# The slots of a mixture-of-experts router: one-hot patterns with the token tile innermost, made by VectorE and ScalarE

## The chip, the cores and the metric

The kernel runs on one core of a Trainium2 chip. A core has five engines, each with its own instruction stream: TensorE (PE in the profile, with its weight loads as PEld), VectorE (DVE), ScalarE (ACT), GpSimd (POOL) and SyncE (SP, which only issues transfers). They work on a memory of 128 partitions (SBUF) and on TensorE's accumulators (PSUM), and wait for each other through semaphores. The metric is the device time of one execution of the whole program, in microseconds (us), as the median of several runs.

## The reference, cut to what matters

Two layers, each an attention and a feed-forward part with layer norms, over 2048 tokens of width 256. The part in question is the last one, a mixture of 64 experts of which each token takes six:

```
logits = x @ gate_w.T                       # 2048 tokens, 64 experts
scores = softmax(logits)
topk_w, topk_ids = top_k(scores, 6)
topk_w = topk_w / sum(topk_w)
comb[token, topk_ids] += topk_w             # 2048 x 64, six entries per row
g, u = split(x @ w_gate_up[e])              # for every expert e, width 176
routed = sum over e of (silu(g) * u * comb[:, e]) @ w_down[e]
shared = (silu(sg) * su) @ ws_down          # one more network for all tokens, width 352
y = x + routed + shared
```

## The kernel before, in words

The program is a sequence of stages with a barrier of all engines between them: constants, `project_qkv`, `attention` and `mlp` of layer 0, `project_qkv` and `attention` of layer 1, then `route`, `experts` and `add_parts`. A stage starts on every engine only when the one before it has ended on every engine.

`route` (line 1284 on) works out which token goes to which expert. The 2048 tokens lie as NTT = 16 tiles of 128: partition p of tile i holds token 128 i + p. The 12288 choices (TOP = 6 per token) get a slot each; 128 slots are one tile of the expert stage, and there are NTILE = 159 such tiles. A choice k of a token thus has a tile number (0 to 158) and a cell number in it (0 to 127), the arrays `tile_i` and `cell_i` of 128 partitions x 16 token tiles x 8. The stage has to turn this table around: for every slot, which token sits there. That is done by matrix products. For choice k and token tile i two patterns are made, both with one row per token: `at_cell[:, k, i, :]`, 128 columns, which holds the token's number plus 1 in the column of its cell and 0 elsewhere, and `at_tile[:, k, i, :]`, 159 columns, which holds 1 in the column of its tile and 0 elsewhere. TensorE adds up the 16 products of choice k in PSUM (`turn_back(k)`, L1541 to L1549; `at_cell` is the stationary operand, loaded into the array, and `at_tile` the moving one), and the result, 128 x 159, holds the token numbers at their slots.

Three engines make the patterns, each in its own program order:

- VectorE makes all `at_cell`: `mark_cells(k)` (L1585), 16 operations per choice, each over 128 columns, comparing the row 0..127 with the token's cell and multiplying by its number. Between the choices stand other steps: `mul(1, m)` (L1574), which multiplies the two halves of the shared network, and the copies of `owner` (L1673, L1674).
- GpSimd makes `at_tile` of the choices 0, 2 and 4 (L1411 to L1417), 16 operations of 159 columns each, with nothing else to do in this time.
- ScalarE makes `at_tile` of the choices 1, 3 and 5: `mark_tiles(k, h)` (L1443), for each half of the token tiles 8 operations for the distance of the column from the tile number, and one over the whole half that turns distance 0 into 1 and all others into 0. Between these stand `gate(1, m)` (the activation of the shared network) and `take(1)` (L1432): four copies of shared results out of the two PSUM buffers `ps_t`, for which TensorE's `down(1)` (L1499) waits before it writes the third and fourth result.

TensorE runs `gate_up(1, 1)`, `gate_up(1, 2)`, `turn_owner()`, `down(1)` and then `turn_back(0)` to `turn_back(5)`, in this order. VectorE then adds up the six results: `fold(0)` to `fold(2)` after `turn_back(2)`, `fold(3)` to `fold(5)` after `turn_back(5)` (L1590), and ends the stage with `target` and `source` (L1681 to L1686), the two tables with which GpSimd's gathers and scatters start in the next stage.

Of the kernel before, what the change touches and what calls it, by code (L numbers as in the profile page):

```python
# [26 lines left out]
NTT = T // P  # L27
# [55 lines left out]
def wait(eng, sem, n):  # L83

    if not isinstance(n, int) or n > 0:
        eng.wait_ge(sem, n)
# [11 lines left out]
class NormStats:  # L98
# [1130 lines left out]
TOP = 6  # L1229
# [5 lines left out]
NTILE = (T * TOP - NE) // P + NE  # L1235
# [7 lines left out]
EARLY = 2  # L1243
SHAPED = 9

# [23 lines left out]
def route(nc, tag, x_sb, rows, ident, ident_bf, gate_w, ws_gate_up, ws_down, rows_dram, plan, source, target, shared):  # L1269
# [3 lines left out]
    half = NTT // 2  # L1273
    full = [P, NTT, NE]
    with ExitStack() as ctx:
        s = Scope(nc, ctx, tag)
# [17 lines left out]
        tiles_until = s.sbuf("tiles_until", [NE, NE], BF16)  # L1294
        one = s.sbuf("one", [P, 1])
        count = s.sbuf("count", [NE, P], I32)
        tiles_i = s.sbuf("tiles_i", [NE, P], I32)
        tiles = s.sbuf("tiles", [NE, P], BF16)
        iota_t = s.sbuf("iota_t", [P, 2])
        iota_a = s.sbuf("iota_a", [P, NTILE], F16)  # L1300
        iota_b = s.sbuf("iota_b", [P, P], F16)
        token = s.sbuf("token", [P, NTT])
        until = s.sbuf("until", [P, NE])
        passed = s.sbuf("passed", [P, 2, NE])
# [5 lines left out]
        tile_i = s.sbuf("tile_i", [P, NTT, 8], I32)  # L1310
        cell_i = s.sbuf("cell_i", [P, NTT, 8], I32)
        tile_f = s.sbuf("tile_f", [P, NTT, 8])
        tile_neg = s.sbuf("tile_neg", [P, NTT, 8])
        cell_f = s.sbuf("cell_f", [P, NTT, 8])
        distance = [s.sbuf(f"distance{z}", [P, half, NTILE], F16) for z in range(2)]
        at_tile = s.sbuf("at_tile", [P, TOP, NTT, NTILE], F16)
        at_cell = s.sbuf("at_cell", [P, TOP, NTT, P], F16)
        choice = s.sbuf("choice", [P, NTILE])
# [16 lines left out]
        shaped = s.sem("shaped")  # L1335
# [20 lines left out]
        taken = s.sem("taken")  # L1356
        split_done = s.sem("split_done")
        cells_set = s.sem("cells_set")
        distances_set = s.sem("distances_set")
        pool_tiles_set = s.sem("pool_tiles_set")  # L1360
        tiles_set = s.sem("tiles_set")
        turned_back = s.sem("turned_back")
        block = ctx.enter_context(nc.Block())

        def on_pool(k):

            return k % 2 == 0

        def ps_place(k):
            return ps_a[:, k // 3, (k % 3) * NTILE:(k % 3 + 1) * NTILE]  # L1370
# [14 lines left out]
        def _(pool):  # L1385
            pool.memset(ones[:, :], 1.0).then_inc(ones_set, 1)
            pool.memset(sizes_p[:, :], float(P)).then_inc(ones_set, 1)
            pool.memset(one[:, :], 1.0).then_inc(shaped, 1)
            pool.iota(plan.numbers[:, :], pattern=[[1, NE]], base=0, channel_multiplier=0,
# [3 lines left out]
                               pattern=[[1, P]], channel_multiplier=-1).then_inc(shaped, 1)  # L1393
# [5 lines left out]
                      allow_small_or_imprecise_dtypes=True).then_inc(shaped, 1)  # L1399
            pool.iota(iota_a[:, :], pattern=[[1, NTILE]], base=0, channel_multiplier=0,  # L1400
                      allow_small_or_imprecise_dtypes=True).then_inc(shaped, 1)
            pool.iota(iota_b[:, :], pattern=[[1, P]], base=0, channel_multiplier=0,
                      allow_small_or_imprecise_dtypes=True).then_inc(shaped, 1)
# [6 lines left out]
                .then_inc(rows_set, 1)  # L1410
            pool.wait_ge(split_done, 1)  # L1411
            for k in range(TOP):
                if on_pool(k):
                    for i in range(NTT):
                        ins = pool.tensor_scalar(at_tile[:, k, i, :], iota_a[:, :], tile_f[:, i, k:k + 1], None,
                                                 ALU.is_equal)
                    ins.then_inc(pool_tiles_set, 1)  # L1417

        @block.scalar
        def _(act):  # L1420
# [21 lines left out]
            act.activation(exps[:, :, :], shifted[:, :, :], ACT.Exp).then_inc(exps_done, 1)  # L1442
            def mark_tiles(k, h):  # L1443
                n = k // 2 * 2 + h
                if n == 0:
                    act.wait_ge(split_done, 2)
                wait(act, tiles_set, n - 1)
                for i in range(half):
                    ins = act.activation(distance[h][:, i, :], iota_a[:, :], ACT.Abs,
                                         bias=tile_neg[:, h * half + i, k:k + 1])  # L1450
                ins.then_inc(distances_set, 1)
                act.wait_ge(distances_set, n + 1)
                act.activation(at_tile[:, k, h * half:(h + 1) * half, :], distance[h][:, :, :], ACT.Relu,
                               bias=one[:, :], scale=-1.0).then_inc(tiles_set, 1)

# [4 lines left out]
            take(0)  # L1460
            gate(1, 1)
            mark_tiles(1, 0)
            gate(1, 2)
            mark_tiles(1, 1)
            take(1)
            for k in (3, 5):
                for h in range(2):
                    mark_tiles(k, h)

        @block.tensor  # L1470
        def _(pe):
# [70 lines left out]
            def turn_back(k):  # L1542
                pe.wait_ge(cells_set, k + 1)
                pe.wait_ge(pool_tiles_set if on_pool(k) else tiles_set,
                           (1 if on_pool(k) else 2) * (k // 2 + 1))
                for i in range(NTT):
                    ins = pe.matmul(ps_place(k), at_cell[:, k, i, :], at_tile[:, k, i, :],
                                    start=i == 0, stop=i == NTT - 1)
                ins.then_inc(turned_back, 1)  # L1549
# [25 lines left out]
        def _(dve):  # L1575
# [8 lines left out]

            def mark_cells(k):  # L1585

                for i in range(NTT):
                    ins = dve.tensor_scalar(at_cell[:, k, i, :], iota_b[:, :], cell_f[:, i, k:k + 1],
                                            token[:, i:i + 1], ALU.is_equal, ALU.mult)
                ins.then_inc(cells_set, 1)  # L1590

# [55 lines left out]
            for i in range(NTT):  # L1647
# [6 lines left out]
            dve.drain()  # L1654
            dve.tensor_copy(tile_f[:, :, :], tile_i[:, :, :]).then_inc(split_done, 1)
            dve.tensor_scalar(tile_neg[:, :, :], tile_i[:, :, :], -1.0, None, ALU.mult).then_inc(split_done, 1)
            dve.tensor_copy(cell_f[:, :, :], cell_i[:, :, :])
            mul(1, 0)
# [7 lines left out]
                              ALU.min).then_inc(owned, 1)  # L1666
            mark_cells(0)
            mul(1, 1)
            mul(1, 2)
            mark_cells(1)  # L1670
            mark_cells(2)
# [3 lines left out]
            mark_cells(3)  # L1675
            mark_cells(4)
            mark_cells(5)
            for k in range(TOP):
# [493 lines left out]
```

## Time and profile before

| what | us |
|---|---|
| median of three runs | 1392.05 (1390.01 to 1392.78) |
| the profiled execution, its own time | 1395.51 |
| its span in the trace | 1393.8 |
| the stage `route` in the trace | 832.0 to 911.3 |
| the first transfer of the stage `experts` | 911.55 |

Over the span PE is busy 90%, DVE 55%, ACT 32%, POOL 36%. The shares are means over stages with different limits; the stage `route` is read by itself. The granted clock of TensorE stands at 1.00 for 2.4 GHz and 0.50 for 1.2 GHz.

### The profile page before, as it was taken

To read this page: it belongs to the slowest core of one execution; us is meant where nothing else is said; L and a number is where in the kernel's file an instruction comes from. 1 tells how busy PE (TensorE), PEld (TensorE's weight loads), DVE (VectorE), ACT (ScalarE), POOL (GpSimd) and SP (SyncE) were. 2 spreads that over 40 slices of the span, in tenths; PEclk is the share of its full clock that TensorE was granted. 3 is DMA by queue.
4 is the path that set the end of the run, shared out by engine and by line. 5 is a ranking of instruction groups with operands and counts; after the bars stand their busy time and mean duration, and the time that the engine had idled before them with its cause. 6 is when DMAs were issued, how large, how long until landed. Compare 5 with 4: busy or idle time off the path is not lost. (4 is left out here: it accounts for less than half of the span.)

```text
span 1393.8 us, 21357 instructions
## 1 busy us (share of the span) xinstructions
PE 1253.9 (90%) x6241; PEld 882.5 (63%) x6241; DVE 772.9 (55%) x2026; ACT 451.0 (32%) x889; POOL 494.9 (36%) x594
## 2 busy tenths in 40 slices
PE   5879998988999999969799979669999999999975
PEld 3545555657888888846455546447777777777743
DVE  6658777846634343356445536735555555555556
ACT  2215554456523232222234422712222222222210
POOL 7003332343200000020300001857777777777720
PEclk9959999999999999989899989879999999999988
DMA  8798665601000000027543202076677666743248
GB/s 277 222 211 120 98 94 80 95 10 47 15 0 1 1 1 1 1 68 246 178 116 104 57 25 85 1 237 209 205 208 217 201 194 202 209 130 83 51 155 267
DMA packets 107295, 164.51 MB, mean 118 GB/s; under 512 B 24295, under 2 KB 56923, under 8 KB 107200
## 3 DMA queue, kind: packets, MB, share of 16 engines
q1 hardware_dynamic: 89824, 122.49, 33.5%
q0 software_dynamic: 15264, 38.69, 9.7%
q10 hardware_dynamic: 2112, 2.10, 0.4%
q8 instruction: 56, 0.92, 0.3%
q14 instruction: 39, 0.32, 0.1%
HBM read 122.43 MB, written 48.69 MB: 123 GB/s over the span
## 5 line engine op out<-in xcount | busy, mean ns | idle before, releaser
L1809 PE MATMUL experts_ps_gu<-experts_wgu,experts_xt 128*128 x636 | 227.3, 480 | 2.2 <-ACT experts_xt L1855 2.2
L941 DVE TENSOR_REDUCE att_mx<-att_ps 128x1 f32<-128x512 f32 (+3 forms) x240 | 151.8, 652 | 91.9 <-PE att_ps L739 53.3
L739 PE MATMUL att_ps<-stacks_ks,stacks_qs 96*128 96x512 f32 (+4 forms) x384 | 156.8, 476 | 31.0 <-PEq L165 16.4
L1938 POOL DMA_INDIRECT y_parts<-experts_y,moe_target x159 | 163.2, 1026 | 56.9 <-issue 35.7
L1932 POOL DMA_INDIRECT experts_x<-x_rows,moe_source x159 | 155.4, 978 | 58.3 <-issue 46.4
L1855 ACT ACTIVATE experts_xt<-experts_ps_x 128x256 f32<-128x256 f32 x159 | 61.1, 384 | 333.1 <-PE experts_ps_x L1798 327.2
L875 ACT ACTIVATE att_pt<-att_ps 128x1024 f32<-128x1024 f32 (+3 forms) x160 | 121.8, 764 | 135.1 <-PE att_ps L761 134.4
L1829 PE MATMUL experts_ps_y<-experts_wd,experts_ht 96*128 x636 | 163.7, 379 | 0.9 <-DVE experts_ht L1886 0.9
L1809 PEld LDWEIGHTS experts_ps_gu<-experts_wgu,experts_xt 128*128 128x128 f32 x636 | 108.7, 191 | 68.9 <-issue 35.7
L1886 DVE COPY experts_ht<-experts_ps_h 96x256 f32<-96x256 f32 x159 | 66.9, 421 | 120.8 <-PE experts_ps_h L1819 119.9
L739 PEld LDWEIGHTS att_ps<-stacks_ks,stacks_qs 96*128 96x128 f32 (+1 forms) x384 | 80.2, 214 | 83.0 <-issue 43.7
L1829 PEld LDWEIGHTS experts_ps_y<-experts_wd,experts_ht 96*128 96x128 f32 x636 | 109.5, 192 | 9.9 <-issue 1.3
L761 PE MATMUL att_ps<-stacks_qs,stacks_ks 128*128 128x512 f32 (+3 forms) x384 | 111.3, 387 | 3.3 <-DMA stacks_qs<-att_neg_t 2.9
L775 PE MATMUL att_ps_o<-att_pt,stacks_vs 128*32 128x512 f32 (+4 forms) x640 | 113.3, 476 | 0.1
L700 POOL TENSOR_SCALAR_AFFINE_SELECT att_pt<-att_pt 128x256 f32<-128x256 f32 x128 | 54.6, 428 | 160.8 <-ACT att_pt L875 160.8
L1192 PE MATMUL mlp_ps_gu<-mlp_xt,dense_high 128*128 128x512 f32 x256 | 102.5, 400 | 1.5 <-DVE mlp_xt_low L1102 1.5
L1115 DVE TENSOR_TENSOR mlp_inner<-mlp_gs,mlp_ps_gu 128x512 f32<-128x512 f32 x64 | 43.9, 687 | 104.2 <-PE mlp_ps_gu L1192 97.8
L1192 PE MATMUL mlp_ps_gu<-mlp_xt,dense_low 128*128 128x512 f32 x256 | 101.5, 396 | 0.0
L1192 PE MATMUL mlp_ps_gu<-mlp_xt_low,dense_high 128*128 128x512 f32 x256 | 101.2, 395 | 0.0
L1878 DVE TENSOR_TENSOR experts_hid<-experts_gs,experts_ps_gu 128x176 f32<-128x176 f32 x159 | 53.8, 338 | 69.8 <-ACT experts_gs L1863 69.8
L235 POOL MEMSET stacks_values<- 128x2048 f32 (+1 forms) x2 | 2.8, 1394 | 248.0 <-POOLq L2120 247.5
L761 PEld LDWEIGHTS att_ps<-stacks_qs,stacks_ks 128*128 128x128 f32 x384 | 65.0, 200 | 25.9 <-issue 8.5
(224 smaller groups left out, 2234.2 us busy)
## 6 DMA issues: line engine op xcount, KB each, us to landing
experts_wgu<-L_ffn_w_gate_up SPq DMA_DIRECT2D x64, 352.0 KB, 3.5
stacks_qs<-q_parts SPq DMA_DIRECT2D x112, 128.0 KB, 3.4
stacks_ks<-k_parts SPq DMA_DIRECT2D x112, 128.0 KB, 4.2
experts_wd<-L_ffn_w_down SPq DMA_DIRECT2D x64, 192.0 KB, 4.3
combine_got<-y_parts SPq DMA_DIRECT2D x24, 512.0 KB, 8.9
v<-stacks_values SPq DMA_DIRECT2D x4, 1024.0 KB, 6.7
stacks_vs<-v SPq DMA_DIRECT2D x16, 256.0 KB
dense_words<-codes SPq DMA_DIRECT2D x3, 1024.0 KB, 10.0
```

The source lines that it names most:

```text
L739: ins = pe.matmul(out, qs[a][z][0:rows_a, h, i * P:(i + 1) * P], ks[a][z][0:rows_a, h, 0:width(i)], start=a == 0, stop=a == last_part and ...
L761: ins = pe.matmul(out, ks[a][z][:, h, jj * P:(jj + 1) * P], qs[a][z][:, h, off(jj):S], start=a == 0, stop=a == last_part)
L775: ins = pe.matmul(ps_o[h * pitch:(h + 1) * pitch, off(j):S], vs[z][:, j, h * pitch:(h + 1) * pitch], pt[:, j * hu + h, 0:S - off(j)], star ...
L875: act.activation(pt[:, 2 * n:2 * n + 2, 0:cols], ps_2[:, n % 2, :, 0:cols], ACT.Exp, scale=scale).then_inc(exp_done, 1)
L941: dve.tensor_reduce(mx[:, hs[0]:hs[-1] + 1, i], ps_1[:, (u.n * ng + g) % 2, 0:len(hs) * width(i)] .rearrange("p (h w) -> p h w", h=len(hs) ...
L1192: ins = pe.matmul(ps_gu[:, bank, :], a, b, start=j == 0, stop=j == len(products) - 1)
L1809: ins = pe.matmul(ps_gu[:, u.bank, 0:2 * FE], xt[:, u.bank, k, :], at_place(wgu, u, k), start=k == 0, stop=k == KD - 1)
L1829: ins = pe.matmul(ps_y[:, u.bank, 0:D], ht[u.c % 2][:, k, :], at_place(wd, u, k), start=k == 0, stop=k == 1)
L1855: act.activation(xt[:, u.bank, :, :], ps_x[:, 0:KD * P].rearrange("p (k t) -> p k t", k=KD), ACT.Copy)\
L1886: dve.tensor_copy(ht[u.c % 2][:, :, :], ps_h[0:FPAD, 0:2 * P].rearrange("p (k t) -> p k t", k=2))\
L1932: pool.indirect_dma_start(out=x[z][:, :], out_offset=None, in_=rows_dram[:, :], in_offset=bass.IndirectOffsetOnAxis(ap=source[:, n:n + 1], ...
L1938: pool.indirect_dma_start(out=parts_dram[:, :], out_offset=bass.IndirectOffsetOnAxis(ap=target[:, n:n + 1], axis=0), in_=y[n % L][:, :], i ...
```

## The change

The patterns get another layout: the token tile becomes the innermost index. `at_cell` was [128, 6, 16, 128] and becomes [128, 6, 128, 16]; `at_tile` was [128, 6, 16, 159] and becomes [128, 6, 159, 16], still of 16-bit numbers. A constant `numbers` [128, 159, 16] holds the column number, repeated 16 times. VectorE then compares a whole choice in one operation (`mark(k)`): `in_cell`, 128 x 16 = 2048 elements per partition, and `at_tile`, 159 x 16 = 2544. The multiplication by the token number is a step of its own: for the choices 0, 2 and 4 one more operation of VectorE over 2048 elements, for 1, 3 and 5 sixteen operations of ScalarE, one per token tile (`number_cells(k)`), which read and write every sixteenth 16-bit element, a step of 32 bytes. GpSimd and the distances of ScalarE go. TensorE reads both operands of `turn_back` with the same step of 32 bytes.

```diff
-        iota_a = s.sbuf("iota_a", [P, NTILE], F16)
-        iota_b = s.sbuf("iota_b", [P, P], F16)
+        numbers = s.sbuf("numbers", [P, NTILE, NTT], F16)
...
-        at_tile = s.sbuf("at_tile", [P, TOP, NTT, NTILE], F16)
-        at_cell = s.sbuf("at_cell", [P, TOP, NTT, P], F16)
+        tile_half = s.sbuf("tile_half", [P, TOP, NTT], F16)
+        cell_half = s.sbuf("cell_half", [P, TOP, NTT], F16)
+        in_cell = s.sbuf("in_cell", [P, TOP, P, NTT], F16)
+        at_tile = s.sbuf("at_tile", [P, TOP, NTILE, NTT], F16)
+        at_cell = s.sbuf("at_cell", [P, TOP, P, NTT], F16)
...
-        def on_pool(k):
+        def on_scalar(k):
 
-            return k % 2 == 0
+            return k % 2 == 1
...
-            pool.iota(iota_a[:, :], pattern=[[1, NTILE]], base=0, channel_multiplier=0,
+            pool.iota(numbers[:, :, :], pattern=[[1, NTILE], [0, NTT]], base=0, channel_multiplier=0,
...
-            pool.wait_ge(split_done, 1)
-            for k in range(TOP):
-                if on_pool(k):
-                    for i in range(NTT):
-                        ins = pool.tensor_scalar(at_tile[:, k, i, :], iota_a[:, :], tile_f[:, i, k:k + 1], None,
-                                                 ALU.is_equal)
-                    ins.then_inc(pool_tiles_set, 1)
...
-            def mark_tiles(k, h):
...
+            def number_cells(k):
+                act.wait_ge(in_cells_set, k // 2 + 1)
+                for i in range(NTT):
+                    ins = act.activation(at_cell[:, k, :, i], in_cell[:, k, :, i], ACT.Copy, scale=token[:, i:i + 1])
+                ins.then_inc(act_cells_set, 1)
...
             gate(1, 1)
-            mark_tiles(1, 0)
             gate(1, 2)
-            mark_tiles(1, 1)
+            number_cells(1)
             take(1)
-            for k in (3, 5):
-                for h in range(2):
-                    mark_tiles(k, h)
+            number_cells(3)
+            number_cells(5)
...
             def turn_back(k):
-                pe.wait_ge(cells_set, k + 1)
-                pe.wait_ge(pool_tiles_set if on_pool(k) else tiles_set,
-                           (1 if on_pool(k) else 2) * (k // 2 + 1))
+                pe.wait_ge(tiles_set, k + 1)
+                pe.wait_ge(act_cells_set if on_scalar(k) else cells_set, k // 2 + 1)
                 for i in range(NTT):
-                    ins = pe.matmul(ps_place(k), at_cell[:, k, i, :], at_tile[:, k, i, :],
+                    ins = pe.matmul(ps_place(k), at_cell[:, k, :, i], at_tile[:, k, :, i],
                                     start=i == 0, stop=i == NTT - 1)
...
-            def mark_cells(k):
-
-                for i in range(NTT):
-                    ins = dve.tensor_scalar(at_cell[:, k, i, :], iota_b[:, :], cell_f[:, i, k:k + 1],
-                                            token[:, i:i + 1], ALU.is_equal, ALU.mult)
-                ins.then_inc(cells_set, 1)
+            def mark(k):
+
+                tiles_of, cells_of = (x[:, k, :].unsqueeze(1) for x in (tile_half, cell_half))
+                ins = dve.tensor_tensor(in_cell[:, k, :, :], numbers[:, 0:P, :], cells_of.to_broadcast([P, P, NTT]),
+                                        ALU.is_equal)
+                if on_scalar(k):
+                    ins.then_inc(in_cells_set, 1)
+                dve.tensor_tensor(at_tile[:, k, :, :], numbers[:, :, :], tiles_of.to_broadcast([P, NTILE, NTT]),
+                                  ALU.is_equal).then_inc(tiles_set, 1)
+                if not on_scalar(k):
+                    dve.drain()
+                    dve.tensor_tensor(at_cell[:, k, :, :], in_cell[:, k, :, :],
+                                      token_half[:, :].unsqueeze(1).to_broadcast([P, P, NTT]), ALU.mult)\
+                        .then_inc(cells_set, 1)
...
-            dve.tensor_copy(tile_f[:, :, :], tile_i[:, :, :]).then_inc(split_done, 1)
-            dve.tensor_scalar(tile_neg[:, :, :], tile_i[:, :, :], -1.0, None, ALU.mult).then_inc(split_done, 1)
-            dve.tensor_copy(cell_f[:, :, :], cell_i[:, :, :])
+            dve.tensor_copy(tile_half[:, :, :], tile_i[:, :, 0:TOP].rearrange("p i k -> p k i"))
+            dve.tensor_copy(cell_half[:, :, :], cell_i[:, :, 0:TOP].rearrange("p i k -> p k i"))
```

VectorE's program order in the second half of `route`, before (`route_tile_owner` is the table for `turn_owner`, `route_inner` the products of `mul(1, 1)` and `mul(1, 2)`, `moe_owner` the copy after `turn_owner`, `route_place` the first fold):

```order
L1665 TENSOR_SCALAR route_tile_owner<-route_first 128x256
L1588 TENSOR_SCALAR route_at_cell<-route_iota_b,route_cell_f,route_token 128x128 x16
L1582 TENSOR_TENSOR route_inner<-route_gs,route_ps_u 128x512
L1582 TENSOR_TENSOR route_inner<-route_gs,route_ps_u 96x512
L1588 TENSOR_SCALAR route_at_cell<-route_iota_b,route_cell_f,route_token 128x128 x32
L1673 COPY moe_owner<-route_ps_a 128x159
L1674 TENSOR_SCALAR moe_order<-route_ps_a 128x159
L1588 TENSOR_SCALAR route_at_cell<-route_iota_b,route_cell_f,route_token 128x128 x48
L1596 COPY route_place<-route_ps_a 128x159
```

The same place after the change, as far as the owner copy:

```order
L1651 TENSOR_SCALAR route_tile_owner<-route_first 128x256
L1567 TENSOR_TENSOR route_in_cell<-route_numbers,route_cell_half 128x2048
L1571 TENSOR_TENSOR route_at_tile<-route_numbers,route_tile_half 128x2544
L1575 TENSOR_TENSOR route_at_cell<-route_in_cell,route_token_half 128x2048
L1561 TENSOR_TENSOR route_inner<-route_gs,route_ps_u 128x512
L1561 TENSOR_TENSOR route_inner<-route_gs,route_ps_u 96x512
L1567 TENSOR_TENSOR route_in_cell<-route_numbers,route_cell_half 128x2048
L1571 TENSOR_TENSOR route_at_tile<-route_numbers,route_tile_half 128x2544
L1567 TENSOR_TENSOR route_in_cell<-route_numbers,route_cell_half 128x2048
L1571 TENSOR_TENSOR route_at_tile<-route_numbers,route_tile_half 128x2544
L1575 TENSOR_TENSOR route_at_cell<-route_in_cell,route_token_half 128x2048
L1659 COPY moe_owner<-route_ps_a 128x159
```

Sixteen short operations per choice became two (odd choices) or three (even ones), and the tile patterns of all six choices now stand on VectorE.

ScalarE's order from the second activation of the shared network's token chunk 1, before (`route_gs` is the activation, `route_distance` and `route_at_tile` the two steps of `mark_tiles`, `shared_out` the copies of `take(1)`):

```order
L1430 ACTIVATE route_gs<-route_ps_g 128x512
L1449 ACTIVATE route_distance<-route_iota_a,route_tile_neg 128x159 x8
L1453 ACTIVATE route_at_tile<-route_distance,route_one 128x1272
L1430 ACTIVATE route_gs<-route_ps_g 96x512
L1449 ACTIVATE route_distance<-route_iota_a,route_tile_neg 128x159 x8
L1453 ACTIVATE route_at_tile<-route_distance,route_one 128x1272
L1436 ACTIVATE shared_out<-route_ps_t 128x256 x4
L1449 ACTIVATE route_distance<-route_iota_a,route_tile_neg 128x159 x8
```

The same place after the change:

```order
L1419 ACTIVATE route_gs<-route_ps_g 128x512
L1419 ACTIVATE route_gs<-route_ps_g 96x512
L1435 ACTIVATE route_at_cell<-route_in_cell,route_token 128x128 x16
L1425 ACTIVATE shared_out<-route_ps_t 128x256 x4
L1435 ACTIVATE route_at_cell<-route_in_cell,route_token 128x128 x32
```

Nothing of the patterns stands between the two activations any more; ahead of the four copies stand the sixteen multiplications of choice 1 in one run, and they wait for VectorE's `in_cell` of choice 1.

## Rows read from the trace of the kernel before

**Rows 1.** The page's head.

```profile
span 1393.8 us, 21357 instructions
```

**Rows 2.** Waits of TensorE, 862 to 912: waited for, total us, times, longest.

```profile
PE route_ps_a L1547 <- POOL route_at_tile L1415: 9.4, 2, 6.4
PE route_ps_a L1547 <- ACT route_at_tile L1453: 1.9, 1, 1.9
```

**Rows 3.** Timeline 860 to 930: start, us from first start to last end, engine, what.

```profile
859.64 1.90 POOL L1409 TENSOR_TENSOR all_rows<-route_chosen,route_row 128x1024 f32<-128x1024 f32 x1 [25.91 <-DVE route_row L1633]
...
867.33 34.94 POOL L1415 TENSOR_SCALAR route_at_tile<-route_iota_a,route_tile_f 128x159 f16<-128x159 f16 x48 [5.79 <-DVE route_tile_f L1655]
...
869.05 3.91 DVE L1588 TENSOR_SCALAR route_at_cell<-route_iota_b,route_cell_f,route_token 128x128 f16<-128x128 f16 x16
...
874.96 0.69 DVE L1582 TENSOR_TENSOR route_inner<-route_gs,route_ps_u 128x512 f32<-128x512 f32 x1 [2.01 <-PE route_ps_u L1495]
...
878.40 0.68 DVE L1582 TENSOR_TENSOR route_inner<-route_gs,route_ps_u 96x512 f32<-96x512 f32 x1 [2.75 <-PE route_ps_u L1495]
879.00 8.18 DVE L1588 TENSOR_SCALAR route_at_cell<-route_iota_b,route_cell_f,route_token 128x128 f16<-128x128 f16 x32
...
882.01 0.64 ACT L1436 ACTIVATE shared_out<-route_ps_t 128x256 f32<-128x256 f32 x2
...
882.43 2.86 PE L1505 MATMUL route_ps_t<-shared_sd,route_inner 128*128 128x256 f32 x12 [0.43 <-ACT shared_out L1436]
...
885.13 2.45 PE L1547 MATMUL route_ps_a<-route_at_tile,route_at_cell 128*128 128x159 f16 x32
...
885.61 2.64 ACT L1449 ACTIVATE route_distance<-route_iota_a,route_tile_neg 128x159 f16<-128x159 f16 x8
...
887.57 12.05 DVE L1588 TENSOR_SCALAR route_at_cell<-route_iota_b,route_cell_f,route_token 128x128 f16<-128x128 f16 x48
...
902.42 4.32 PE L1547 MATMUL route_ps_a<-route_at_tile,route_at_cell 128*128 128x159 f16 x32 [6.41 <-POOL route_at_tile L1415]
...
906.77 0.32 DVE L1599 TENSOR_SCALAR route_choice<-route_ps_a 128x159 f32<-128x159 f32 x1 [4.52 <-PE route_ps_a L1547]
...
911.06 0.23 DVE L1686 TENSOR_SCALAR moe_source<-route_token_i 128x159 uint32<-128x159 uint32 x1
911.55 0.36 SPq L1764 DMA_DIRECT2D experts_wgu<-L_ffn_w_gate_up  x1
```

**Rows 4.** Stretches: us, busy of PE, PEld, DVE, ACT, POOL, granted clock, DMA, GB/s.

```profile
880.00:884.90 4.90, 4.47 (x21) 3.60 (x20) 4.90 (x21) 3.00 (x7) 4.90 (x7) 1.00 0.01 3
884.90:894.00 9.10, 4.28 (x53) 3.79 (x52) 9.10 (x38) 8.61 (x21) 9.10 (x13) 0.94 0.00 0
894.00:907.00 13.00, 6.32 (x48) 5.82 (x45) 8.02 (x31) 7.36 (x17) 8.27 (x12) 0.52 0.00 1
```

**Rows 5.** VectorE's groups by form: busy us, mean ns of one, idle before.

```profile
L2057 DVE TENSOR_TENSOR all_x<-all_x,combine_got 128x1024 f32<-128x1024 f32 x24 | 29.3, 1222 | 12.9 <-DMA combine_got<-y_parts 11.3
L1623 DVE TENSOR_SCALAR route_mask_bf<-route_left 128x1024 bf16<-128x1024 f32 x1 | 0.7, 693 | 0.1
```

**Rows 6.** Weight loads by line: ns min/median/max; the clock of L1477's third run.

```profile
L814 PEld LDWEIGHTS att_ps_tr<-all_ident,att_att x48: 137/140/224, 158.5 to 812.8; 128*128 128x128 f32 x48
L1477 PEld LDWEIGHTS route_ps_t<-all_ident,all_rows x16: 197/217/234, 832.0 to 837.8; 128*128 128x128 f32 x16
L801 PEld LDWEIGHTS att_ps_tr<-all_ident,att_neg 128*32 128x32 f32 x16 | 1.6, 98 | 1.0 <-issue 0.5
836.90:838.00 1.10, 1.10 (x11) 1.10 (x11) 0.00 (x0) 0.00 (x0) 0.00 (x0) 1.00 0.23 77
L1547 PEld LDWEIGHTS route_ps_a<-route_at_tile,route_at_cell x96: 95/101/152, 884.9 to 906.4; 128*128 128x128 f16 x96
```

**Rows 7.** From the chain in order of time: four fp32 products of 512 columns.

```profile
1347.94 1.72 PE combine_ps_g L1997 x4
```

**Rows 8.** GpSimd's groups by form: the constant row of 159 numbers.

```profile
L1400 POOL IOTA route_iota_a<- 128x159 f16 x1 | 0.3, 282 | 0.0
```

More of the change, by code:

```diff
@@ L1243 @@
 EARLY = 2
-SHAPED = 9
+SHAPED = 8
 class SharedExperts:
@@ L1294, in route @@
         tiles_until = s.sbuf("tiles_until", [NE, NE], BF16)
-        one = s.sbuf("one", [P, 1])
         count = s.sbuf("count", [NE, P], I32)
@@ L1299, in route @@
         iota_t = s.sbuf("iota_t", [P, 2])
-        iota_a = s.sbuf("iota_a", [P, NTILE], F16)
-        iota_b = s.sbuf("iota_b", [P, P], F16)
+        numbers = s.sbuf("numbers", [P, NTILE, NTT], F16)
         token = s.sbuf("token", [P, NTT])
+        token_half = s.sbuf("token_half", [P, NTT], F16)
         until = s.sbuf("until", [P, NE])
@@ L1311, in route @@
         cell_i = s.sbuf("cell_i", [P, NTT, 8], I32)
[L1312 to L1315, printed above, removed]
-        at_tile = s.sbuf("at_tile", [P, TOP, NTT, NTILE], F16)
-        at_cell = s.sbuf("at_cell", [P, TOP, NTT, P], F16)
+        tile_half = s.sbuf("tile_half", [P, TOP, NTT], F16)
[3 more added lines that the diff above has]
+        at_cell = s.sbuf("at_cell", [P, TOP, P, NTT], F16)
         choice = s.sbuf("choice", [P, NTILE])
@@ L1356, in route @@
         taken = s.sem("taken")
-        split_done = s.sem("split_done")
+        in_cells_set = s.sem("in_cells_set")
         cells_set = s.sem("cells_set")
-        distances_set = s.sem("distances_set")
-        pool_tiles_set = s.sem("pool_tiles_set")
+        act_cells_set = s.sem("act_cells_set")
         tiles_set = s.sem("tiles_set")
@@ L1387, in _ @@
             pool.memset(sizes_p[:, :], float(P)).then_inc(ones_set, 1)
-            pool.memset(one[:, :], 1.0).then_inc(shaped, 1)
             pool.iota(plan.numbers[:, :], pattern=[[1, NE]], base=0, channel_multiplier=0,
@@ L1399, in _ @@
                       allow_small_or_imprecise_dtypes=True).then_inc(shaped, 1)
-            pool.iota(iota_a[:, :], pattern=[[1, NTILE]], base=0, channel_multiplier=0,
+            pool.iota(numbers[:, :, :], pattern=[[1, NTILE], [0, NTT]], base=0, channel_multiplier=0,
                       allow_small_or_imprecise_dtypes=True).then_inc(shaped, 1)
-            pool.iota(iota_b[:, :], pattern=[[1, P]], base=0, channel_multiplier=0,
+            pool.iota(token_half[:, :], pattern=[[P, NTT]], base=1, channel_multiplier=1,
                       allow_small_or_imprecise_dtypes=True).then_inc(shaped, 1)
@@ L1442, in _ @@
             act.activation(exps[:, :, :], shifted[:, :, :], ACT.Exp).then_inc(exps_done, 1)
-            def mark_tiles(k, h):
[L1444 to L1454, printed above, removed]
+            def number_cells(k):
[3 more added lines that the diff above has]
+                ins.then_inc(act_cells_set, 1)
             for m in range(nm):
@@ L1666, in _ @@
                               ALU.min).then_inc(owned, 1)
-            mark_cells(0)
+            mark(0)
             mul(1, 1)
             mul(1, 2)
-            mark_cells(1)
-            mark_cells(2)
+            mark(1)
+            mark(2)
             dve.wait_ge(owner_turned, 1)
@@ L1674, in _ @@
             dve.tensor_scalar(plan.order[:, :], ps_owner, 1.0, None, ALU.add)
-            mark_cells(3)
-            mark_cells(4)
-            mark_cells(5)
+            mark(3)
+            mark(4)
+            mark(5)
             for k in range(TOP):
```

## The prediction

> **What bounds the kernel now.** I read the page's head for the span [rows 1], then the timeline of the stage `route`, because every stage ends at a barrier and only the end of this one can move. The stage ends with VectorE's last table at 911.06 + 0.23 = 911.29, and the next stage's first transfer leaves at 911.55 [rows 3]. Followed back from there: VectorE's last three folds begin at 906.77, after a wait of 4.52 for TensorE; TensorE's last 32 products begin at 902.42, after a wait of 6.41 for GpSimd's tile patterns; and GpSimd has worked on these without a gap since 867.33, for 34.94 [rows 3]. TensorE's waits say the same: 9.4 us for GpSimd, 1.9 for ScalarE, none for VectorE's cell patterns [rows 2]. So GpSimd sets the end, VectorE (its last 48 cell operations run from 887.57 to 899.62) comes 2.7 us ahead of it and ScalarE close to that. From the last product (902.42 + 4.32 = 906.74) to the end of the stage lie 4.55 us of folds, and that tail stays as it is.
>
> **What goes.** GpSimd's 48 operations, and with them TensorE's wait. VectorE's 96 cell operations: 3.91 for the first 16, 8.18 and 12.05 for the others, 24.1 in all [rows 3].
>
> **What VectorE gets.** Six comparisons of 2048 elements, six of 2544, three multiplications of 2048, all with 16-bit operands whose innermost 16 elements lie together. No 16-bit operation of two tensors is in the trace. Bounds: at one element per cycle the fp32 row gives 1.22 us for 1024 elements [rows 5], so 2.4 for 2048 (2.3 if a fixed part of some 0.15 is counted once) and 2.8 for 2544; at two per cycle 1.22 and 1.48. That VectorE can do two per cycle shows in 693 ns for 1024 elements with a 16-bit result, though of one source [rows 5]. I take two per cycle. Then an even choice costs 1.22 + 1.48 + 1.22 = 3.9 us and an odd one 2.7. The first stands from 869.05 to 873.0, inside the wait for TensorE that ends at 874.96 [rows 3], so it delays nothing. Choice 1 starts after the last product of the shared network, at 879.08: `in_cell` is ready at 880.3, and all patterns of VectorE by about 895, 4.5 us sooner than before.
>
> **What ScalarE gets.** 48 multiplications of 128 columns with a step of 32 bytes on both sides, in place of 48 distances of 159 contiguous columns at 2.64 / 8 = 0.33 us each [rows 3] and the six passes after them. Contiguous they would take 0.33 less 31 columns of 0.84 ns, 0.30. What a step of 32 bytes costs is the open price of this change, on ScalarE and more so on TensorE.
>
> **The price of the step.** Nothing in the trace steps by 32 bytes. The nearest rows are transposes, which load 128 fp32 columns as weights: contiguous ones take 137 ns at the least, 140 in the middle [rows 6], those with every second column, a step of 8 bytes, 197 at the least [rows 6], also at granted clock 1.00 [rows 6]. Since 32 contiguous columns take 98 [rows 6], a contiguous column costs about (140 - 98) / 96 = 0.45 ns, and one at a step of 8 bytes about 0.45 more, 0.9: the step doubles it. Lower bound: the step costs nothing, products stay at 2.45 / 32 = 77 ns at the full clock and 4.32 / 32 = 135 at the low one [rows 3]. Upper bound: the cost goes on in proportion, four times 0.9 = 3.6 ns per column. Between them: contiguous 16-bit weights load in 95 ns against 137 for fp32 [rows 6], so neighbours share a read; a 16-bit column that lies alone needs at least the read of an fp32 one, 1.72 / 4 / 512 = 0.84 ns [rows 7], and twice that, if being alone doubles it as in the weight rows, 1.67 ns. I take 1.67, which is also near the geometric middle of 0.9 and 3.6. A product of 159 moving columns then takes 265 ns in place of 77 to 135; its weights (128 x 1.67 = 214) are loaded beside it and add nothing. A multiplication on ScalarE takes 0.30 + 128 x 0.83 ns = 0.41.
>
> The Trainium skill, in "SBUF — State Buffer" (Door 1), says that steps up to 16 bytes are free, 4 fp32 or 8 bf16 elements, and that an access which moves to a new 16-byte line pays. By that the 8-byte rows should read like contiguous ones; 197 against 137 ns says otherwise, and the measurement decides; for the 32 bytes here page and row point the same way. "Vector Engine (DVE) Microarchitecture Reference" (5.2) has VectorE at 1.73 ns for each element that lies alone against 1.05, and 2.50 at a small step; no run here shows it. As an estimate, 1.73 would make six products' groups 26.4 us and end the stage 11 us late, 2.50 some 23 late.
>
> **The sum.** Choice 1's sixteen multiplications hold ScalarE from 880.3 to 886.9. Behind them stand the four copies of `take(1)`, which ran at 882.01 before [rows 3], and TensorE waits for the first one to go on with `down(1)`: 0.43 before [rows 3], now until 887.3, so 4.9 us later than 882.43. That second half took 2.7 us at full clock (882.43 to 885.13). TensorE will have stood still for 5 us, and in the stretch where it stood still for 1.9 and 6.4 the clock was 0.52 [rows 2, 4]; at the low clock the half is 5.4 long, I take 4.2: the first `turn_back` begins at 891.5. By then the patterns of choices 0 to 2 lie ready, and 96 products of 265 ns follow without a gap: 25.5, until 917.0. ScalarE finishes choice 3 at about 898.6 and choice 5 at 905.2, each before TensorE needs it (904.2 and 912.8). With the tail of 4.55 the stage ends at 921.5, 10.2 us later than 911.29. The stages behind start 10.2 later and are unchanged. GpSimd's longer constant, 2544 numbers at the rate of 282 ns for 159 [rows 8] at most 4.5 us, lies inside its 25.91 idle [rows 3].
>
> The span of 1393.8 belongs to an execution of 1395.51, 3.5 above the median of 1392.05; 1395.5 + 10.2 = 1405.7 for such an execution, and 1392.05 + 10.2 = 1402.3 for the median. I say 1402.
>
> **The rivals.**
> *The step is nearly free* (faster). Place: TensorE's products and ScalarE's multiplications. At 77 to 135 ns and 0.30 us: ScalarE's choice 1 ends at 885.2, `down(1)` at 888.3 to 889.8, then ScalarE sets the pace: choice 3 at 893.9 to 895.3, choice 5 at 898.8 to 900.2, last products 1.3 to 2.2 more, tail 4.55: the stage ends at 904.7 to 907.0, 4.3 to 6.6 early, 1385.5 to 1387.8. For it: removing 9.4 us of waits. Against it: the weight rows.
> *The step costs what 8 bytes do*, 0.9 ns: a product 148 ns, a choice on ScalarE 5.1 us; it ends at 907.3 to 908.8, 1388 to 1389.6. With gaps or a longer low clock this is no change. The crossing point lies where 890.5 + 15.26 x + 4.55 = 911.29 (15.26 thousand columns at x ns): 1.06 ns per column. Below it the change is faster, above it slower; 2.8 us to either side, 0.2% and about what a measurement can tell from nothing, are 0.88 and 1.25 ns.
> *The step costs in proportion*: 2.5 to 3.6 ns per column make 38 to 55 us of products, 20 to 44 late: 1415 to 1436.
> *VectorE takes one element per cycle* because of the repeated operand: the patterns of choice 5 come some 16 us later (its `in_cell` at 908.4 in place of 893.4), ScalarE's choice 5 at 913 to 915, the stage ends at 919 to 924 even with fast products, 8 to 13 late. Against it: the innermost 16 elements are contiguous in all operands.
>
> **How the numbers follow.** The forecast, 1.25 to 2.3 ns per column, which is 2.8 to 20 late (1395 to 1412): 0.50. Nearly free, below 0.88: 0.24, faster. Between 0.88 and 1.25: 0.16, within 0.2%. Proportional: 0.05. One element per cycle: 0.05. Faster is 0.24, same 0.16, slower 0.50 + 0.05 + 0.05 = 0.60. The range from 1387 to 1412 leaves out the fastest half of the first rival (0.12) and the proportional one (0.05); the forecast's own is 1395 to 1412.
>
> **What would show it.** In the profile after: the mean spacing of the 96 products of `turn_back` (265 ns forecast, under 140 refutes it), whether they run without a gap from about 891 to 917, whether TensorE's wait ahead of `down(1)`'s second half is about 5 us on ScalarE's copies, ScalarE's multiplications 0.41 apart, VectorE's comparisons 1.22 and 1.48, and GpSimd idle. If TensorE waits for ScalarE ahead of the last products, the step is cheap and the first rival holds; comparisons of 2.3 and 2.8 would mean the last.

## The result, and the profile after the change

The kernel after the change takes 1414.09 us (median of 4 runs, 1411.10 to 1416.43) against 1392.41 before in the same session: a ratio of 1.0152, 95% interval 1.0121 to 1.0184. Slower was right; 1402 was not, and the time lies 2 us above the range. Timed again later, in the last of the experiments, the ratio was 1.0127 (1.0106 to 1.0149).

The profiled execution took 1416.43 us. The head of its page:

```profile
span 1414.7 us, 21223 instructions
```

What TensorE waits for in the stage `route` after the change (waited for, total us, times, longest):

```profile
PE route_ps_t L1485 <- ACT shared_out L1425: 7.6, 1, 7.6
```

Where GpSimd's 9.4 us stood [rows 2] there is nothing; the wait that has grown, from 0.43 [rows 3] to 7.6, is the one for `take(1)`'s copies. The timeline of the stage after the change (start, us from first start to last end, engine, what):

```profile
872.01 0.29 DVE L1651 TENSOR_SCALAR route_tile_owner<-route_first 128x256 bf16<-128x256 f32 x1
872.22 1.22 DVE L1567 TENSOR_TENSOR route_in_cell<-route_numbers,route_cell_half 128x2048 f16<-128x2048 f16 x1
873.35 1.48 DVE L1571 TENSOR_TENSOR route_at_tile<-route_numbers,route_tile_half 128x2544 f16<-128x2544 f16 x1
874.92 1.23 DVE L1575 TENSOR_TENSOR route_at_cell<-route_in_cell,route_token_half 128x2048 f16<-128x2048 f16 x1
...
883.52 9.12 ACT L1435 ACTIVATE route_at_cell<-route_in_cell,route_token 128x128 f16<-128x128 f16 x16 [3.05 <-DVE route_in_cell L1567]
...
892.91 4.59 PE L1485 MATMUL route_ps_t<-shared_sd,route_inner 128*128 128x256 f32 x12 [7.64 <-ACT shared_out L1425]
897.34 28.30 PE L1526 MATMUL route_ps_a<-route_at_tile,route_at_cell 128*128 128x159 f16 x96
...
925.68 0.32 DVE L1586 TENSOR_SCALAR route_choice<-route_ps_a 128x159 f32<-128x159 f32 x1 [11.36 <-PE route_ps_a L1526]
...
930.15 0.23 DVE L1672 TENSOR_SCALAR moe_source<-route_token_i 128x159 uint32<-128x159 uint32 x1
```

VectorE's comparisons are as cheap as forecast, and done at 898.1. ScalarE's sixteen multiplications for choice 1 last 9.1 us; behind them waits `take(1)`, and TensorE waits for that. Then 96 products run for 28.3 us without a gap, where before 32 of them took 2.45 or 4.32 [rows 3]. The stretches of these products (us, busy of PE, PEld, DVE, ACT, POOL, granted clock, DMA, GB/s) show what they do not depend on:

```profile
897.30:911.60 14.30, 14.30 (x50) 7.21 (x49) 0.79 (x1) 14.06 (x27) 0.00 (x0) 0.71 0.00 1
911.60:925.70 14.10, 14.04 (x48) 6.79 (x46) 2.28 (x8) 4.09 (x8) 0.00 (x0) 0.50 0.00 0
```

There are 48 to 50 products in 14 us at a granted clock of 0.71 and at 0.50 alike: the clock no longer sets their pace, as it did before (77 ns a product at the full clock, 135 at the low one).

Up to the tile owner's row both kernels do the same; before the change it stood here in the timeline:

```profile
868.84 0.29 DVE L1665 TENSOR_SCALAR route_tile_owner<-route_first 128x256 bf16<-128x256 f32 x1
```

From the start of that row to the end of the step it is now 930.38 - 872.01 = 58.4 us, and was 911.29 [rows 3] - 868.84 = 42.5: 15.9 us are lost here. The difference of the medians is 21.7; the other 6 us are a question of their own.

### The profile page after: what moved, and what is told of

It reads as the page before. It is cut to its first block and busy times, and to the rows that moved or that the text cites. A ratio compares the mean times of both kernels' runs of the same rounds, so it can differ in the third digit from the quotient of the medians.

```text
span 1414.7 us, 21223 instructions
## 1 busy us (share of the span) xinstructions
PE 1279.7 (90%) x6241; PEld 892.1 (63%) x6241; DVE 768.9 (54%) x1944; ACT 454.8 (32%) x883; POOL 461.9 (33%) x545
```

## The experiments

The theory: each 16-bit element of the moving operand that lies alone costs TensorE one read of about 1.8 ns, and the weights are loaded beside it for nothing; ScalarE's queue adds its 7.3 us. Its rivals: weights and moving operand share one way in and their costs add up; the cost goes on growing in proportion to the step.

**A table of steps.** To the kernel after the change are added 16 products for each pair (step of the weights, step of the moving operand), all with 128 x 159 elements, and 8 multiplications for each pair (step read, step written) on ScalarE. Steps are in 16-bit elements. The pairs of TensorE are, in this order, (1,1) twice, (1,2), (1,4), (1,8), (1,16), (1,32), (2,1), (4,1), (8,1), (16,1) and (16,16); the first and the last in the code:

```diff
+            for i in range(NTT):
+                pe.matmul(ps_u[:, 0, 0:NTILE], part(cells_flat, P, 1, i), part(tiles_flat, NTILE, 1, i), start=True, stop=True)
...
+            for i in range(NTT):
+                pe.matmul(ps_u[:, 0, 0:NTILE], part(cells_flat, P, 16, i), part(tiles_flat, NTILE, 16, i), start=True, stop=True)
```

> The kernel after the change with extra work that nothing reads: behind the last product of the route stage TensorE does 16 further products for each pair (step of the weights, step of the moving operand), in 16-bit elements, and behind its last multiplication ScalarE does 8 further ones of 128 elements for each pair (step read, step written). Its whole time says nothing; the spacing of the products of one pair does. Theory 1 (the moving operand sets the pace alone, each of its elements that lies alone in a 16-byte line takes 1.84 ns, and the weight load lies hidden beside it): pair (1,1) about 80 ns, or what a weight load takes; (1,2) not above 110; (1,4) about 150; (1,8), (1,16) and (1,32) all about 293, and (16,16) the same 293; (16,1) far below, 130 to 170, which is the strided weight load alone. Theory 2 (weights and moving operand are read through one path, and their costs add at about 1.02 ns per lone element): (1,16) about 165 to 200, (16,1) about 200, (16,16) 293. Theory 3 (the loss grows with the step, not with the line): (1,8) about half of (1,16), and (1,32) about twice of it. ScalarE: the pair (1,1) 0.30 us apart as its other operations on 128 elements, (16,16) 0.55; theory A (read and write each cost something): (16,1) and (1,16) each about 0.42; theory B (the write alone): (16,1) 0.30 and (1,16) 0.55; theory C (the read alone): the other way round.

Measured: TensorE's rows in the timeline of this kernel, one for each pair in the order above, from the second (1,1) on:

```profile
922.21 2.34 PE L1609 MATMUL route_ps_u<-route_at_tile,route_at_cell 128*128 128x159 f16 x16
924.34 1.72 PE L1611 MATMUL route_ps_u<-route_at_tile,route_at_cell 128*128 128x159 f16 x16
925.89 2.47 PE L1613 MATMUL route_ps_u<-route_at_tile,route_at_cell 128*128 128x159 f16 x16
928.18 4.69 PE L1615 MATMUL route_ps_u<-route_at_tile,route_at_cell 128*128 128x159 f16 x16
932.70 4.77 PE L1617 MATMUL route_ps_u<-route_at_tile,route_at_cell 128*128 128x159 f16 x16
937.29 4.48 PE L1619 MATMUL route_ps_u<-route_at_tile,route_at_cell 128*128 128x159 f16 x16
941.59 2.31 PE L1621 MATMUL route_ps_u<-route_at_tile,route_at_cell 128*128 128x159 f16 x16
943.70 2.21 PE L1623 MATMUL route_ps_u<-route_at_tile,route_at_cell 128*128 128x159 f16 x16
945.75 1.31 PE L1625 MATMUL route_ps_u<-route_at_tile,route_at_cell 128*128 128x159 f16 x16
946.90 1.31 PE L1627 MATMUL route_ps_u<-route_at_tile,route_at_cell 128*128 128x159 f16 x16
948.06 4.85 PE L1629 MATMUL route_ps_u<-route_at_tile,route_at_cell 128*128 128x159 f16 x16
```

and the clock that was granted in some of these stretches (the last three columns: clock, DMA, GB/s):

```profile
922.20:924.30 2.10, 2.10 (x18) 2.10 (x17) 0.00 (x0) 0.50 0.02 4
...
925.90:928.20 2.30, 2.30 (x20) 1.86 (x18) 0.00 (x0) 1.00 0.03 7
928.20:932.70 4.50, 4.50 (x19) 1.88 (x17) 0.00 (x0) 0.92 0.00 0
932.70:937.30 4.60, 4.60 (x18) 2.04 (x17) 0.00 (x0) 0.50 0.00 0
...
946.90:948.00 1.10, 1.10 (x19) 1.10 (x18) 0.00 (x0) 1.00 0.00 0
```

The weight loads of (16,1), by form (busy us, mean ns of one):

```profile
L1627 PEld LDWEIGHTS route_ps_u<-route_at_tile,route_at_cell 128*128 128x128 f16 x16 | 1.2, 144 | 0.0
```

The time of a product is the distance from one row's start to the next, over 16. With a moving step of 8 bytes (1,4) it is 143 ns at the full clock, with 16 bytes 282, 32 bytes 287, 64 bytes 269. The cost doubles from 8 to 16 bytes and grows no further (why 64 bytes are a little cheaper is open), and it is about the same at a clock of 0.92 and 0.50: the proportional theory has fallen. A step of 32 bytes in the weights alone (16,1) takes 72.5 ns, no more than 16 bytes (8,1) with 72, and not above the 77 of contiguous operands [rows 3]; the first theory had expected 130 to 170. With both steps 287 becomes 292: the shared way has fallen too. The price is 282 / 159 = 1.8 ns for a read, whatever it brings: a step of 8 bytes, at which two elements lie in 16 bytes, makes 0.9 per column.

The Trainium skill, "SBUF — State Buffer" (Specifications), wants at least two hits in each 16-byte line for full bandwidth. That the cost ends rising at 16 bytes agrees; that two hits are enough does not: 143 ns against 72 at the full clock of 2.4 GHz. At 1.2 GHz, where contiguous products take 2.13 / 16 = 133, a price of 143 would hardly show; this is an estimate from these two numbers, the pair (1,4) ran at the full clock alone.

ScalarE, same kernel, the pairs (read, write) of (1,1), (16,1), (1,4), (1,8), (1,16) and (16,16) (groups by form: busy us, mean ns of one; one overlaps the next, so the spacing is (busy - one) / 7):

```profile
L1458 ACT ACTIVATE route_exps<-route_in_cell,route_token 128x128 f16<-128x128 f16 x8 | 2.6, 415 | 0.0
...
L1474 ACT ACTIVATE route_exps<-route_in_cell,route_token 128x128 f16<-128x128 f16 x8 | 3.4, 511 | 0.0
...
L1482 ACT ACTIVATE route_exps<-route_in_cell,route_token 128x128 f16<-128x128 f16 x8 | 2.6, 551 | 0.0
...
L1486 ACT ACTIVATE route_exps<-route_in_cell,route_token 128x128 f16<-128x128 f16 x8 | 4.9, 1047 | 0.0
...
L1490 ACT ACTIVATE route_exps<-route_in_cell,route_token 128x128 f16<-128x128 f16 x8 | 4.6, 978 | 0.0
...
L1494 ACT ACTIVATE route_exps<-route_in_cell,route_token 128x128 f16<-128x128 f16 x8 | 4.6, 978 | 0.0
```

The spacing is 0.31 us contiguous, 0.42 with the read 32 bytes apart, 0.29 with writes 8 bytes apart, 0.55 at 16 bytes and 0.52 at 32, and 0.52 with both 32 bytes apart. So read and write do not add up: the dearer side sets the pace, and it is the write. None of the three theories said that; B comes nearest.

**`take(1)` first.**

```diff
-            number_cells(1)
             take(1)
+            number_cells(1)
```

> The kernel after the change with ScalarE's four copies of the second half of the shared experts' output ahead of its multiplications for choice 1. Theory 1 (those copies stood 7.6 us too long behind the multiplications; 48 multiplications 0.55 us apart then become the chain): TensorE goes on with the second half about 7.5 us earlier, near 890 instead of 897 it begins with choice 0, ScalarE's multiplications run from about 890 to 916.5, TensorE waits for choice 5 and ends near 921.3, so the step ends 3 to 4.5 us earlier: ratio to the kernel after the change 0.997, to the one before about 1.0125. Rival (the wait behind the multiplications is the whole loss and nothing follows it): 7.6 us earlier, ratio to before about 1.010. Rival (TensorE's 96 products alone set the end): no earlier at all if they begin no earlier.

Measured: 1409.85 us, ratio 1.0125 (1.0094 to 1.0155). The end of this kernel's stage in the timeline:

```profile
885.33 4.87 PE L1526 MATMUL route_ps_a<-route_at_tile,route_at_cell 128*128 128x159 f16 x16
...
885.81 26.76 ACT L1435 ACTIVATE route_at_cell<-route_in_cell,route_token 128x128 f16<-128x128 f16 x48
...
895.11 23.65 PE L1526 MATMUL route_ps_a<-route_at_tile,route_at_cell 128*128 128x159 f16 x80 [4.91 <-ACT route_at_cell L1435]
```

The wait of 7.6 goes and one of 4.9 for ScalarE's cells takes its place, ahead of choice 1 and not of choice 5; the step takes 53.9 us from the tile owner, 4.5 less than 58.4. So removing the queue's wait is worth 4.5, not 7.6. The ratio is the expected one, though the new wait stands in another place than was expected.

**Odd cells side by side.** ScalarE writes, and TensorE loads as weights, contiguous cells for choices 1, 3 and 5:

```diff
-                    ins = act.activation(at_cell[:, k, :, i], in_cell[:, k, :, i], ACT.Copy, scale=token[:, i:i + 1])
+                    ins = act.activation(cell_rows[:, k // 2, i, :], in_cell[:, k, :, i], ACT.Copy, scale=token[:, i:i + 1])
...
-                    ins = pe.matmul(ps_place(k), at_cell[:, k, :, i], at_tile[:, k, :, i],
+                    ins = pe.matmul(ps_place(k), cell_rows[:, k // 2, i, :] if on_scalar(k) else at_cell[:, k // 2, :, i], at_tile[:, k, :, i],
```

> The kernel after the change, but the ScalarE multiplications of choices 1, 3 and 5 write their 128 numbers next to each other, and TensorE loads the weights of these choices from neighbouring elements; the even choices and every tile pattern are as after the change. Theory 1 (the moving operand alone sets the pace of a product): products of odd choices stay about 293 ns apart like those of the even ones. Theory 2 (weights and moving operand add on one path): odd ones fall to about 165 to 200 ns, 96 products take about 23.5 us instead of 28.3. ScalarE: about 0.42 us a multiplication if read and write share the loss (choice 1 in 6.7 us, TensorE's second half 2.4 us earlier, step 2.4 us shorter under theory 1, 7 us under theory 2); 0.30 us if the write alone costs (choice 1 in 4.9 us, step 4.2 or 9 us shorter); 0.55 us if the read alone costs (nothing or 4.8 us).

Measured: 1405.31 us, ratio 1.0105 (1.0078 to 1.0131). ScalarE's first group in the timeline, and TensorE's 48 odd and 48 even products by form:

```profile
875.32 6.76 ACT L1436 ACTIVATE route_cell_rows<-route_in_cell,route_token 128x128 f16<-128x128 f16 x16 [3.05 <-DVE route_in_cell L1568]
```

```profile
L1527 PE MATMUL route_ps_a<-route_at_tile,route_at_cell 128*128 128x159 f16 x48 | 14.6, 473 | 0.0
L1527 PE MATMUL route_ps_a<-route_at_tile,route_cell_rows 128*128 128x159 f16 x48 | 14.3, 467 | 0.0
```

Contiguous weights make products 2% shorter; the first theory holds in the kernel as in the table. Choice 1 takes ScalarE 6.8 us in place of 9.1. The step is 56.6 us long, 1.8 less than 58.4; what its time gains beyond that lies outside the step.

**Half of the change.** Only the cells have the token tile innermost, all by VectorE; the tile patterns come from GpSimd and ScalarE as before. TensorE's line, against the kernel before:

```diff
-                    ins = pe.matmul(ps_place(k), at_cell[:, k, i, :], at_tile[:, k, i, :],
+                    ins = pe.matmul(ps_place(k), at_cell[:, k, :, i], at_tile[:, k, i, :],
```

> Half of the change: the cell patterns are made by VectorE with the token tile innermost (two operations for each choice, ScalarE multiplies nothing), and the tile patterns are as before the change (159 neighbouring elements for each token tile, by GpSimd for even choices and by ScalarE for odd ones). So only the weights of the products have the step of 32 bytes, the moving operand has none. Theory 1 (moving operand alone): the products are 80 to 160 ns apart, TensorE waits for GpSimd's last tile patterns as it did before, the step ends within 1 us of where it ended before: ratio to before 0.9985 to 1.001. Theory 2 (both add on one path): 200 ns apart, 19 us for 96 products from about 891, the end 3 to 4 us later than before, ratio 1.0025. If some 5 us of the loss lie outside the step and come from the arrays' new places, they would partly be here too: ratio 1.003 with products as in theory 1.

Measured: 1404.91 us, ratio 1.0078 (1.0047 to 1.0109): no theory had that. The step takes 50.4 us from the tile owner, 7.9 more than before. The products are as the first theory says, 32 from 889.30 in 2.48 us. But they wait 18.7 us for GpSimd, before 9.4 [rows 2], whose 48 operations take 42.90 in place of 34.94 [rows 3]. From the timeline:

```profile
871.50 42.90 POOL L1419 TENSOR_SCALAR route_at_tile<-route_iota_a,route_tile_f 128x159 f16<-128x159 f16 x48 [5.79 <-DVE route_tile_f L1661]
...
889.30 2.48 PE L1551 MATMUL route_ps_a<-route_at_tile,route_at_cell 128*128 128x159 f16 x32
```

TensorE's wait for GpSimd, and then two stretches of GpSimd alone (us, busy and operations, clock, DMA, GB/s):

```profile
PE route_ps_a L1551 <- POOL route_at_tile L1419: 18.7, 2, 12.2
```

```profile
888.60:896.00 7.40, 7.40 (x5) 0.86 0.00 1
896.20:904.00 7.80, 7.80 (x13) 0.50 0.00 0
```

These are five operations in 7.4 us while VectorE compares and multiplies, with two tensors each time, and thirteen in 7.8 while it stands still; before the change it was 13 in 9.10, beside VectorE's operations on one tensor [rows 4]. The Trainium skill, "SBUF — State Buffer" (Who interferes with whom), has a VectorE instruction with two inputs in SBUF contend with a GpSimd instruction that reads SBUF; the trace agrees, at 1.5 against 0.6 us each.

**Tile patterns by VectorE.** The half change, but the contiguous tile patterns of choices 0, 4 and 5 come from VectorE, that of 2 from GpSimd, those of 1 and 3 from ScalarE:

```diff
+                if k in ON_VECTOR:
+                    dve.tensor_tensor(at_tile[:, k, :, :],
+                                      iota_a[:, :].unsqueeze(1).to_broadcast([P, NTT, NTILE]),
+                                      tile_half[:, k, :].unsqueeze(2).to_broadcast([P, NTT, NTILE]),
+                                      ALU.is_equal).then_inc(vector_tiles_set, 1)
```

> The half change (cell patterns token tile innermost by VectorE, tile patterns with 159 neighbouring elements) with the tile patterns shared out anew: VectorE makes those of choices 0, 4 and 5 in one comparison each, GpSimd only that of choice 2, ScalarE those of 1 and 3. Theory 1 (what held the half change back was GpSimd, which finished a tile in 1.5 to 1.6 us beside VectorE's 16-bit operations on two tensors and in 0.6 us without them; the strided weights cost the products nothing): VectorE is done some 26 to 29 us behind the tile owner, depending on whether a comparison with 159 neighbouring results takes 1.5 or 2.7 us; TensorE ends 2 us later, the step 35 us behind the tile owner against 42.5 before: ratio about 0.995. Rival (the weights' step does slow the products, or the new arrays' places cost time outside the step): 0.998 to 1.002. Rival (VectorE's comparison along the 159 is slowed beyond 2.7 us by the number it repeats): above 1.000.

Measured: 1387.12 us against 1394.63, ratio 0.9941 (0.9916 to 0.9966): faster than both kernels. From its timeline:

```profile
871.08 0.33 DVE L1681 TENSOR_SCALAR route_tile_owner<-route_first 128x256 bf16<-128x256 f32 x1
...
895.66 4.99 PE L1555 MATMUL route_ps_a<-route_at_tile,route_at_cell 128*128 128x159 f16 x48 [3.70 <-ACT route_at_tile L1457]
...
896.36 2.80 DVE L1602 TENSOR_TENSOR route_at_tile<-route_iota_a,route_tile_half 128x2544 f16<-128x2544 f16 x1
...
906.51 0.23 DVE L1702 TENSOR_SCALAR moe_source<-route_token_i 128x159 uint32<-128x159 uint32 x1
```

The step ends 35.7 us behind the tile owner (forecast 35). The 16 operations left to GpSimd take 21.20 us beside VectorE's, 1.3 each. A comparison with the repeated number innermost takes VectorE 2.80 us, 1.1 ns per element, where with the token tile innermost it takes 1.48; but 1.3 us more on VectorE for a pattern buys TensorE 16 x (293 - 77) ns = 3.5 us at the full clock, 2.5 at the low one.

**The same with choice 5's tiles by ScalarE**, ON_SCALAR (1, 3, 5) in the code:

> As the kernel with choices 0, 4 and 5 by VectorE, but ScalarE makes the tile pattern of choice 5 as well, so VectorE does 0 and 4 only. Theory 1: ScalarE is last, 32.6 us behind the tile owner, as it was in the half change; TensorE's last 16 products and the folds follow, 39 us in all: ratio about 0.9975, 3 to 4 us later than its neighbour. Rival (VectorE's operations are the later ones): the same time as its neighbour or less.

Measured: 1392.46 us, ratio 0.9992 (0.9976 to 1.0008), the step 39.5 us. The step is as expected; that it is 2.9 us shorter than before the times cannot tell from nothing. ScalarE's last pattern is ready at 899.97, and TensorE begins on it at 900.12.

**After the change once more**, unaltered:

> The kernel after the change, unaltered, once more. From the tile owner to the end of the step its trace had 58.4 us against 42.5, 15.9 longer, but its time was some 21 us above the one before. Theory 1 (the other 5 us are spread of the stages around it, of which 1.5 us come from one more expert tile at the low clock): 1.0115 to 1.0135 this time, the time from the tile owner on again 58.4 us. Rival (the new arrays cost 5 us outside the step): 1.015 again, with the tile owner 3 us later than in the traces of before.

Measured: 1411.73 us, ratio 1.0127 (1.0106 to 1.0149). Tile owner and end of the step in the trace:

```profile
866.35 0.29 DVE L1651 TENSOR_SCALAR route_tile_owner<-route_first 128x256 bf16<-128x256 f32 x1
...
924.32 0.23 DVE L1672 TENSOR_SCALAR moe_source<-route_token_i 128x159 uint32<-128x159 uint32 x1
```

The step takes 58.2 us again, while the tile owner now comes 2.5 us earlier than in the trace of before and 5.7 earlier than in the first one after. Over all traces it lies between 863.8 and 873.0 in no order that follows the edits: what stands ahead of the stage is spread.

Behind the step something comes back in both traces of this kernel. The experts' third and fourth tile, after the change and then before it (timelines):

```profile
947.06 2.71 PE L1795 MATMUL experts_ps_gu<-experts_wgu,experts_xt 128*128 x4 [0.71 <-ACT experts_xt L1841]
...
951.61 1.35 PE L1795 MATMUL experts_ps_gu<-experts_wgu,experts_xt 128*128 x4
```

```profile
927.47 1.45 PE L1809 MATMUL experts_ps_gu<-experts_wgu,experts_xt 128*128 x4 [0.71 <-ACT experts_xt L1855]
...
930.07 1.41 PE L1809 MATMUL experts_ps_gu<-experts_wgu,experts_xt 128*128 x4
```

The third tile runs at the low clock in both traces after the change (2.71 us at 0.50) and at the full one before. From the end of the step to the start of the fourth tile it is 951.61 - 930.38 = 21.2 us after the change, 21.0 in the second trace, and 930.07 - 911.29 = 18.8 before: 2.2 to 2.5 us more. 15.9 and some 2.3 make 18.2, a ratio of 1.0131, inside both intervals.

That the change itself brings this is not shown. The same stretch lasts 17.5 to 17.8 us, with one such slow tile, in the kernels with odd cells side by side, with tiles by VectorE and with choice 5's tiles by ScalarE, and 21.8 and 21.9, with three, where `take(1)` comes first and in half of the change. What sets the number of slow tiles is open.

## Why the prediction was wrong in size

- *What goes, and VectorE's share*: right. TensorE's wait for GpSimd is gone; VectorE takes 1.22, 1.48 and 1.23 us as forecast, and TensorE waits for none of its patterns.
- *The price of the step on TensorE*: the kind was right, one price for each element read alone, but the term was mis-sized, by the most of all. 1.67 ns per column was taken, from the read of an fp32 column doubled; the spacing is (28.30 - 0.47) / 95 = 293 ns, 1.84 per column. 25.5 us became 28.3: 2.8 us. That it came this near was luck in part. The fp32 price follows the clock (twelve fp32 products took 2.86 us at the full clock [rows 3, 4] and 4.59 at 0.60), the price of a lone read does not. And the doubling was taken from the duration of single weight loads [rows 6]. That does grow with the step, from a median of 101 ns [rows 6] to 144 in the table's (16,1), but there the product took 72.5. That the weights add nothing was right, up to the 2% of the odd cells.
- *ScalarE's multiplication*: the step that failed. 0.41 us was one charge for read and write together; it is, within 0.01, what the strided read alone takes. The strided write, which went unpriced, takes 0.52 to 0.55. Choice 1 took 9.1 us and not 6.6, and TensorE's second half of `down(1)` began 7.3 us late (20.9 behind the tile owner, before 13.6 [rows 3]) and not 4.9: 2.4 us.
- *The low clock after the wait*: near; 4.43 us for that half against 4.2, a value picked between 2.7 and 5.4, at a clock of 0.60. The folds: 4.74 against 4.55.
- *The sum*: 10.2 + 2.4 (ScalarE) + 0.2 (the low clock) + 2.8 (the products) + 0.2 (the folds) = 15.8, the 15.9 measured.
- *The stages behind unchanged*: not so; 2.2 to 2.5 us more until the fourth expert tile, a term put at nothing. Its cause stays open.
- *The range*: its end at 1412 came from 20 us of loss at 2.3 ns per column on the median shown. The step's 15.9 were inside it. The 2.3 behind the step were not in it, nor was the spread of the stages ahead, whose end lies within 9 us over all traces; of the 21.7 of the first comparison some 3.5 are left to that.
- *The rivals*: a nearly free step, 8-byte prices and one element per cycle are refuted by the rows above; the proportional one by the table. (At 0.9 ns a product of 159 columns takes 143 ns, not the 148 that was written; the table's 8-byte row has 143.) The crossing at 1.06 ns per column was not tested by itself: the faster kernel has products of 77 ns, but also another share of the work.

## What to carry to other kernels

Lay a pattern out for the engine that streams it: the token tile innermost saved VectorE 1.3 us on a pattern and cost TensorE 2.5 to 3.5, because TensorE's moving operand pays 1.8 ns for every read of its own, while weights with the same step made the products no longer (72.5 ns). Price a strided operation on its read and on its write apart, and ask what waits behind it in its queue. And before VectorE is given operations on two tensors, look at what GpSimd does at the same time.

## What the runs showed that I had not expected

- Weights with a step of 32 bytes cost a product nothing (72.5 ns), though one load lasts 144 ns in place of 101, as it lasts 60 longer with an 8-byte step in the fp32 transposes [rows 6].
- The moving operand's price does not know the clock: 282 ns at a granted clock of 0.92, 287 at 0.50.
- ScalarE's multiplication of 128 elements takes 0.29 us with writes 8 bytes apart, no more than contiguous, and 0.55 and 0.52 with 16 and 32 bytes.
- Beside VectorE's operations on two 16-bit tensors GpSimd's take 1.5 us in place of 0.6, enough to turn half of this change into a loss of 0.8%.
